# VectorE applies mean and inverse deviation to the rows ahead of each feed-forward, and every step has a new place

## The diff under test

`ffn_norm` moves from ScalarE to VectorE: one instruction subtracts the mean and multiplies by the inverse deviation, with two scalars per row. GpSimd's `power` ends after the power for this norm; the negated mean and the shift are made only for the gate's norm. In the last pass no product of gate and up is on GpSimd any more (two were), so ScalarE's copies of their up halves go too. One block of the third pass has its product with C moved within GpSimd's list; their number there stays. All slots are new; the diff of `SLOT` is cut to the steps around the normalisation.

```diff
@@ -102,7 +102,7 @@
                   (0, 0, 1, 1),
                   (1, 1, 0, 0, 0, 0, 0, 1),
                   (0, 0, 1, 1),
-                  (0, 0, 1, 1))
+                  (0, 0, 0, 0))
 
@@ -124,7 +124,7 @@
 
 C_ON_POOL = ((1, 1, 0, 0, 0, 1, 0, 1),
              (0, 0, 0, 0, 0, 0, 1, 0),
-             (1, 0, 1, 0, 0, 1, 0, 0),
+             (0, 0, 1, 0, 0, 1, 1, 0),
...
-    "gate_power": (-120, -95, 163, 210, 444, 483),
+    "gate_power": (-112, -106, 187, 215, 431, 485),
-    "ffn_stats": (78, 131, 198, 277, 340, 387, 462, 539, 749),
+    "ffn_stats": (78, 141, 201, 269, 341, 390, 464, 575, 735),
-    "ffn_aggr": (79, 132, 202, 279, 340, 394, 463, 555, 750),
+    "ffn_aggr": (78, 141, 204, 270, 344, 392, 471, 581, 745),
-    "ffn_power": (82, 136, 191, 273, 346, 405, 473, 658, 781),
+    "ffn_power": (60, 156, 203, 272, 360, 394, 480, 705, 767),
-    "ffn_norm": (80, 150, 210, 281, 350, 398, 469, 575, 685),
+    "ffn_norm": (86, 150, 208, 279, 355, 397, 473, 594, 760),
-    "turn_x": (79, 142, 213, 276, 340, 394, 475, 589, 676),
+    "turn_x": (78, 144, 201, 276, 344, 391, 460, 609, 720),
-    "keep_xt": (90, 152, 213, 285, 358, 415, 478, 590, 704),
+    "keep_xt": (88, 159, 214, 281, 362, 404, 478, 581, 752),
-    "add_y": (78, 131, 198, 271, 334, 385, 459, 531, 717),
+    "add_y": (77, 139, 198, 268, 335, 386, 459, 572, 683),
-    "route_w": (220, 291, 483, 609, 750),
+    "route_w": (221, 289, 485, 608, 771),
...
@@ -873,14 +873,6 @@
                                              bias=shift[0][:, t:t + 1], scale=rstd[0][:, t:t + 1]).then_inc(gate_ready, 1)
                 nc.scalar.preload_act_table_set("exp_and_others")
 
-            def ffn_norm(p):
-                act.wait_ge(shift_ready[1], p + 1)
-                if p >= 2:
-                    full(act, ("turn_x", p - 2))
-                for i, t in enumerate(tiles(p)):
-                    nc.scalar.activation(xn[:, p % 2, i, :], xs[:, TT * batch(p) + t, :], ACT.Identity,
-                                         bias=shift[1][:, i:i + 1], scale=rstd[1][:, i:i + 1]).then_inc(ffn_normed, 1)
-
             def keep_xt(p):
                 if p >= 2:
                     for kind in ("gate", "up"):
@@ -959,8 +951,6 @@
                         seed_y(p)
                     elif kind == "gate_silu":
                         gate_silu(p)
-                    elif kind == "ffn_norm":
-                        ffn_norm(p)
                     elif kind == "keep_xt":
                         keep_xt(p)
                     elif kind == "keep_up":
@@ -1048,6 +1038,14 @@
                 if p >= 1:
                     dve.wait_ge(ffn_normed, tiles_before(p))
                 stats(1, 0, TT * batch(p) + tiles(p)[0], len(tiles(p)))
+
+            def ffn_norm(p):
+                dve.wait_ge(rstd_ready[1], p + 1)
+                if p >= 2:
+                    full(dve, ("turn_x", p - 2))
+                for i, t in enumerate(tiles(p)):
+                    nc.vector.tensor_scalar(xn[:, p % 2, i, :], xs[:, TT * batch(p) + t, :], mv[1][:, i, 0:1],
+                                            rstd[1][:, i:i + 1], ALU.subtract, ALU.mult).then_inc(ffn_normed, 1)
 
             def silu(p, j):
                 n = first_group(p) + j
@@ -1158,6 +1156,8 @@
                         ffn_stats(p)
                     elif kind == "ffn_aggr":
                         aggregate(1, len(tiles(p)), tiles_before(p))
+                    elif kind == "ffn_norm":
+                        ffn_norm(p)
                     elif kind == "top2":
                         top2(p)
                     elif kind == "route_w":
@@ -1212,6 +1212,8 @@
                 pool.wait_ge(var_ready[which], times + 1)
                 nc.gpsimd.tensor_tensor(rstd[which][:, 0:n], ve[which][:, 0:n], half[:, 0:n], ALU.pow)\
                     .then_inc(rstd_ready[which], 1)
+                if which:
+                    return
                 nc.gpsimd.tensor_tensor(nmean[which][:, 0:n], mv[which][:, 0:n, 0], minus[:, 0:n], ALU.mult)\
                     .then_inc(rstd_ready[which], 1)
                 pool.wait_ge(rstd_ready[which], 2 * times + 2)
```

More of the change, by code:

```diff
@@ L135 @@
 SLOT = {
[L136 to L152, removed]
[3 rows of a table removed]
-    "c_pool": (-53, -43, -43, -43, -43, -8, -8, 25, 25, 25, 25, 25, 25, 25, 117, 117, 144, 144, 155, 155, 155, 168,
[3 rows of a table removed]
-    "seed_y": (-59, 102, 154, 222, 278, 342, 420, 459, 551),
-    "sum_half": (51, 72, 86, 129, 174, 210, 235, 266, 281, 306, 337, 380, 412, 435, 487, 504, 592, 638),
@@ L162 @@
-    "gate_y": (51, 75, 124, 128, 185, 197, 230, 265, 317, 332, 366, 381, 443, 451, 498, 518, 591, 699),
-    "gate_stats": (-112, -28, 157, 217, 420, 478),
-    "gate_aggr": (-111, -28, 170, 217, 425, 479),
-    "gate_power": (-120, -95, 163, 210, 444, 483),
-    "gate_silu": (-97, -45, 183, 228, 438, 486),
-    "turn_y": (72, 131, 212, 268, 315, 385, 453, 553, 662),
-    "add_y": (78, 131, 198, 271, 334, 385, 459, 531, 717),
-    "ffn_stats": (78, 131, 198, 277, 340, 387, 462, 539, 749),
-    "ffn_aggr": (79, 132, 202, 279, 340, 394, 463, 555, 750),
@@ L171 @@
-    "ffn_power": (82, 136, 191, 273, 346, 405, 473, 658, 781),
-    "ffn_norm": (80, 150, 210, 281, 350, 398, 469, 575, 685),
-    "turn_x": (79, 142, 213, 276, 340, 394, 475, 589, 676),
-    "keep_xt": (90, 152, 213, 285, 358, 415, 478, 590, 704),
-    "route": (227, 278, 476, 613, 712),
-    "top2": (218, 288, 478, 590, 750),
-    "route_exp": (217, 293, 484, 610, 723),
-    "route_w": (220, 291, 483, 609, 750),
-    "gate": (82, 105, 114, 123, 154, 156, 169, 180, 213, 228, 230, 230, 241, 245, 249, 269, 278, 278, 287, 293, 299,
-             299, 311, 325, 346, 350, 372, 385, 407, 410, 433, 433, 480, 480, 487, 488, 498, 500, 500, 554, 607, 616,
-             618, 634, 723, 726, 737, 746),
@@ L182 @@
[L182 to L200, removed]
@@ L201 @@
-    "down": (133, 134, 212, 212, 274, 297, 326, 385, 385, 404, 471, 472, 574, 577, 672, 773),
-    "add_down": (145, 215, 285, 317, 354, 403, 416, 476, 559, 660, 766, 814),
+    "make_a": (-30,),
+    "constants": (-118,),
+    "conv": (-112, -105, -70, -55, -51, -36, 3, 9, 28, 37),
+    "conv_silu": (-112, -111, -65, -37, -19, 4, 37, 39, 54, 58),
+    "conv_u": (-18, 11, 45, 47, 52, 68),
+    "project_x": (-105, -37, 29, 165, 287),
+    "keep_x": (-111, -10, 58, 195, 296),
+    "project_dt": (-87, -36, 48, 197, 293),
@@ new lines @@
+    "dt_abs": (-84, -3, 60, 205, 314),
+    "dt_exp": (-84, 19, 78, 207, 319),
+    "dt_more": (20, 20, 86, 210, 321),
+    "dt_ln": (-77, 30, 78, 218, 334),
+    "lost": (-84, -43, 72, 205, 326),
+    "log": (-83, -23, 72, 228, 361),
+    "delta": (-56, -10, 76, 233, 362),
+    "delta_u": (-39, -8, 76, 237, 362),
+    "times_b": (-102, -98, -91, -84, -78, -75, -6, 4, 8, 11, 32, 52, 59, 61, 92, 94, 103, 111, 134, 149, 163, 165,
[3 rows of a table added]
+    "c_pool": (-84, -40, -40, -40, -40, -2, -2, 27, 27, 27, 27, 27, 27, 27, 105, 105, 105, 105, 161, 161, 161, 189,
[3 rows of a table added]
@@ new lines @@
+    "seed_y": (-85, 79, 139, 200, 269, 356, 398, 462, 557),
+    "sum_half": (20, 57, 108, 128, 149, 174, 217, 261, 286, 310, 349, 373, 411, 437, 492, 536, 591, 610),
+    "gate_y": (59, 74, 113, 131, 185, 191, 246, 267, 323, 330, 374, 386, 447, 450, 504, 543, 565, 665),
+    "gate_stats": (-105, -22, 161, 216, 420, 477),
+    "gate_aggr": (-94, -19, 165, 217, 428, 478),
+    "gate_power": (-112, -106, 187, 215, 431, 485),
+    "gate_silu": (-42, -26, 180, 231, 440, 486),
+    "turn_y": (63, 130, 196, 273, 314, 374, 446, 586, 699),
@@ new lines @@
+    "add_y": (77, 139, 198, 268, 335, 386, 459, 572, 683),
[5 more added lines that the diff above has]
+    "keep_xt": (88, 159, 214, 281, 362, 404, 478, 581, 752),
+    "route": (210, 279, 460, 629, 750),
+    "top2": (221, 286, 477, 601, 760),
@@ new lines @@
+    "route_exp": (220, 286, 485, 620, 753),
+    "route_w": (221, 289, 485, 608, 771),
+    "gate": (80, 103, 103, 124, 144, 156, 162, 169, 212, 212, 220, 235, 235, 239, 241, 257, 276, 280, 288, 291, 296,
+             308, 315, 322, 350, 351, 369, 373, 408, 422, 422, 428, 463, 466, 492, 497, 508, 513, 534, 536, 643, 645,
+             666, 666, 760, 760, 778, 778),
+    "tanh": (100, 104, 115, 142, 162, 164, 175, 194, 225, 229, 232, 241, 243, 249, 251, 273, 281, 286, 301, 305, 321,
+             330, 338, 346, 368, 372, 379, 395, 422, 436, 439, 448, 481, 485, 488, 490, 495, 501, 525, 527, 588, 624,
+             635, 654, 755, 759, 780, 786),
@@ new lines @@
+    "silu": (104, 111, 126, 141, 165, 170, 176, 198, 223, 231, 232, 243, 243, 248, 254, 277, 288, 293, 300, 305, 325,
+             328, 337, 346, 368, 377, 381, 399, 427, 438, 447, 452, 479, 481, 489, 493, 498, 504, 526, 530, 604, 653,
+             670, 682, 682, 682, 682, 682),
+    "up": (80, 112, 125, 132, 158, 163, 171, 175, 201, 213, 224, 234, 238, 242, 255, 255, 286, 287, 289, 291, 305,
```

(14 more changed lines are left out.)

## The computation

```python
def _layernorm(x, axis=-1, eps=1e-05):
    m = jnp.mean(x, axis=axis, keepdims=True)
    v = jnp.var(x, axis=axis, keepdims=True)
    return (x - m) / jnp.sqrt(v + eps)

def step(state, xs):            # in the mixer, over 256 tokens
    d_t, B_t, C_t, u_t = xs
    dA = jnp.exp(d_t[..., None] * A)
    state = state * dA + (d_t * u_t)[..., None] * B_t[:, None, :]
    y_t = jnp.einsum('ben,bn->be', state, C_t)
    return (state, y_t)
# after the scan: y = (y + D * u) * silu(z)

# L0 feed-forward:  (silu(x @ w_gate.T) * (x @ w_up.T)) @ w_down.T
# L1 feed-forward:  sum over the best two experts e of
#                   weights[:, e] * ((silu(x @ w1[e]) * (x @ w3[e])) @ w2[e])

x = x + _L0_xattn_ref(ctx_1024, _layernorm(x), ...)
x = x + _L0_ffn_ref(_layernorm(x), ...)
x = x + _L1_xattn_ref(ctx_1024, _layernorm(x), ...)
x = x + _L1_ffn_ref(_layernorm(x), ...)
```

## The kernel as it stood

| | before |
|---|---|
| median of three runs | 366.78 us |
| the profiled execution's own time | 371.45 us |
| its span in the profile | 368.6 us |
| mean granted TensorE clock | 0.949 |
| TensorE busy | 322.0 us, 87% |
| VectorE busy | 287.1 us, 78% |
| GpSimd busy | 273.8 us, 74% |
| ScalarE busy | 262.2 us, 71% |

### Its profile

How to read it: one execution, slowest core, us unless ns; L and a number is a source line. 1 busy time by engine, 2 the same in 40 slices (tenths; PEclk the granted TensorE clock), 3 DMA queues, 4 the chain that set the end, 5 groups by cost and what they waited for, 6 DMA issues and landing times.

```text
span 368.6 us, 5571 instructions
## 1 busy us (share of the span) xinstructions
PE 322.0 (87%) x1700; PEld 217.1 (59%) x1700; DVE 287.1 (78%) x402; ACT 262.2 (71%) x561; POOL 273.8 (74%) x212
## 2 busy tenths in 40 slices
PE   3877498649988989599889999999999999999996
PEld 2642143237666647345664667778877756776765
DVE  1170998899989979869998789989999779966130
ACT  2499998877756989868765889854687786743271
POOL 0117999999999999789974999999999467331211
PEclk9989599858999999889989999999999999999999
DMA  7369756963874530018332530078230114000000
GB/s 227 115 159 227 307 110 152 318 259 98 193 145 108 121 106 17 1 33 196 87 86 57 122 102 15 2 167 153 54 76 11 29 30 115 2 15 17 0 14 14
DMA packets 33437, 37.42 MB, mean 102 GB/s; under 512 B 3288, under 2 KB 31896, under 8 KB 32640
## 3 DMA queue, kind: packets, MB, share of 16 engines
q1 hardware_dynamic: 33120, 36.81, 38.7%
q10 hardware_dynamic: 288, 0.26, 0.3%
HBM read 18.97 MB, written 1.31 MB: 55 GB/s over the span
## 4 chain that ended last, share of the span: by engine, by line
PE 23%; POOL 19%; issue 8%; DVE 4%; ACT 4%; POOLq 0%; ACTq 0%; DVEq 0%
POOL ring L1184 9%; PE gen L696 8%; PE gen L727 4%; POOL ring L1197 4%; PE hp L696 3%; POOL hid L1204 3%; PE yps L645 2%; PE gen L716 2%; DVE ring L993 1%; ACT upc L921 1%; ACT hp L847 1%; POOL rstd L1213 1%; POOL val L508 1%; POOL val L503 1%; POOL val L518 1%
## 5 line engine op out<-in xcount | busy, mean ns | idle before, releaser
L1184 POOL TENSOR_TENSOR ring<-spread,bcrep 128x1024 f32<-128x1024 f32 (+2 forms) x72 | 151.4, 2118 | 4.5 <-DMA spread<-val 3.7
L847 ACT ACTIVATE hp<-spread,par 128x256 f32<-128x256 f32 (+2 forms) x288 | 115.5, 443 | 25.0 <-DVE ring L1000 16.3
L993 DVE TENSOR_TENSOR_SCAN hp<-hp,ring 128x1024 f32<-128x1024 f32 (+2 forms) x53 | 104.3, 1968 | 3.5 <-POOL ring L1184 2.0
L696 PE MATMUL gen<-w,xnt 128*128 128x352 f32 x216 | 74.1, 484 | 6.5 <-ACT upc L921 4.1
L1204 POOL TENSOR_TENSOR hid<-th,upc 128x352 f32<-128x352 f32 (+1 forms) x25 | 26.2, 1052 | 47.5 <-ACT upc L921 27.8
L696 PEld LDWEIGHTS gen<-w,xnt 128*128 128x128 f32 x216 | 39.7, 195 | 32.1 <-ACT upc L921 6.2
L1000 DVE TENSOR_TENSOR ring<-hp,bcrep 128x1024 f32<-128x1024 f32 (+1 forms) x53 | 56.0, 1057 | 0.8
L993 DVE TENSOR_TENSOR_SCAN ring<-hp,ring 128x1024 f32<-128x1024 f32 x19 | 43.3, 2282 | 3.9 <-ACT hp L847 3.9
L1197 POOL TENSOR_TENSOR ring<-ring,bcrep 128x1024 f32<-128x1024 f32 x19 | 44.7, 2356 | 0.0
L613 PE MATMUL gen<-ctxt,hid 128*128 128x512 f32 (+1 forms) x64 | 31.7, 658 | 12.9 <-DVE hid L1123 7.7
L727 PE MATMUL gen<-w,hid 128*128 128x256 f32 x176 | 39.9, 381 | 0.1
(11 more groups left out here) (118 smaller groups left out, 399.3 us busy)
## 6 DMA issues: line engine op xcount, KB each, us to landing
spread<-val SPq DMA_DIRECT2D x112, 128.0 KB, 2.3
bcrep<-bc_rows SPq DMA_DIRECT2D x32, 256.0 KB, 6.5
w<-w_t SPq DMA_DIRECT2D x3, 1408.0 KB, 8.7
spread<-val SPq DMA_DIRECT2D x32, 64.0 KB, 2.0
xs<-x SPq DMA_DIRECT2D x2, 512.0 KB, 7.5
wg<-w_gate_t SPq DMA_DIRECT2D x1, 1024.0 KB, 5.1
wu<-w_up_t SPq DMA_DIRECT2D x1, 1024.0 KB, 6.9
wd<-w_down_t SPq DMA_DIRECT2D x1, 1024.0 KB, 9.0
```

The source lines that it names most:

```text
L696: last = nc.tensor.matmul(ps[:, 0:EC], tokens(p)[:, k, i * P:(i + 1) * P], w[:, k, EC * c:EC * (c + 1)], start=(k == 0), stop=(k == KX - 1))
L847: ins = nc.scalar.activation(states(hp[k % 2][:], p, n)[:, m, :], spread[:, g, 0, h, 0:n], ACT.Exp, scale=aneg[:, a:a + 1])
L993: nc.vector.tensor_tensor_scan(by_b if c_on_pool(k) else tile, tile, by_b, 0.0, ALU.mult, ALU.add)\
L1184: ins = nc.gpsimd.tensor_tensor(to, spread[:, g, 1, h, 0:n].unsqueeze(1).to_broadcast([P, NM, n]), rows_bc(p, 0), ALU.mult)
```

## A guess before measuring

GpSimd and VectorE were taken to bound 60 to 150 us, TensorE 230 us nearly to the end. Gains of 1.3, 0.2 and 1.0 us, 2.5 off 366.78, gave 364.3; 0.4 back for waits made 364.7 us, range 360.5 to 368.6.

## Timing with the edit

Slower: a run takes 2.4% more time than it did.

| | before | after |
|---|---|---|
| median | 367.98 us of 6 runs (366.72 to 370.1) | 377.69 us of 6 runs (375.56 to 378.57) |
| ratio | | 1.0236, 95% interval 1.0195 to 1.0276 |
| profiled execution's own time | 371.45 us | 375.6 us |
| span in the profile | 368.6 us | 373.7 us |
| TensorE busy | 322.0 us | 318.1 us |

The kernel became 2.4% slower, about 8.7 us by the ratio. The profiled execution of the kernel before (371.45 us) was slower than all of its six runs and that of the changed kernel one of its faster ones, so the two traces show only 5.1 us of that. TensorE's mean granted clock is no cause of it: 0.949 before and 0.954 after.

What follows compares the result with a forecast made beforehand.

Steps and rivals of the forecast that it cites:

- Waits that the new order makes: Whole kernel: 0.4 us given back for waits that the new order may make, raising 364.3 to 364.7 us.
- Each application between 214 and 427 ns: VectorE's 16 normalisations, priced from a tensor_scalar of twice the width (427 ns): 3.4 to 6.8 us in all.
- VectorE's load: Before 280 us: VectorE, nearly full, is loaded in return, one reason only half of GpSimd's 2.7 us is kept.
- GpSimd's relief: Before 280 us, six or seven passes: about 2.7 us of GpSimd time taken away, half kept, 1.3 us.
- The last pass's products on VectorE: At the end: two VectorE products of 395 ns replace both ScalarE copies and the GpSimd product; 1.0 us goes.
- The last normalisation: Last pass, variance to normalised rows: loses 0.4 us of GpSimd, partly hidden by other TensorE work; 0.2 us gained.
- The way to slower that was named: VectorE may inherit ScalarE's 11.7 us wait for GpSimd; half, less gains, gives 370.2 us; slower by over 0.2%: 0.22.

## Afterwards

### Why the prediction was wrong

Forecast were 364.7 us (360.5 to 368.6) and faster; measured were 377.69 us against 367.98, 2.4% slower. The main cause is the new places of the steps, which make TensorE wait for other steps than the normalisation. With the new places, and with VectorE's normalisation freed of its waits for GpSimd and cut to 8 of 256 columns, the kernel still lost 1.65% (1.09 to 2.21), about 6.1 us; with the new places and the normalisation left on ScalarE it lost 3.07%. The second cause is that VectorE's new operation waits for whatever GpSimd is running: with a form of it that has no such wait (it writes a running result per row as well, and other values than the plain one) the changed kernel lost 1.55% instead of 2.36%, so 0.8%, some 3 us, are these waits.

TensorE's waits, added up over each whole profile from the listed waits, tell the two apart. "Freed" stands for the form without the wait for GpSimd:

| places, normalisation | span us | waits for normalised rows us | all other waits us |
|---|---|---|---|
| old, ScalarE (the kernel before) | 368.6 | 5.1 | 38.4 |
| new, VectorE (the kernel after) | 373.7 | 8.4 | 43.6 |
| new, ScalarE | 375.6 | 9.4 | 41.4 |
| new, VectorE freed | 371.3 | 6.4 | 42.6 |
| new, VectorE freed, 8 columns | 370.9 | 5.9 | 43.2 |
| old, VectorE freed | 371.0 | 9.5 | 39.3 |
| old, VectorE | 393.1 | 22.7 | 43.7 |

All rows with the new places also have the last pass's products on VectorE. The last row shows that other waits can grow as well when everything comes 27 us late, so the rows without waits for GpSimd are the ones to compare.

In the kernel after, 5.2 us of the added waits are for other steps and 3.3 us for normalised rows. With the wait for GpSimd gone and 8 columns left, the rows account for 0.8 us and the other steps for 4.8: the place of the normalisation itself costs little there. Two waits stand out and grow in every kernel with the new places: those for GpSimd's product with C (`ring`) and those of the experts' gate and up products for VectorE's step after the activation (`th`). In the kernel before:

```profile
PE gen L665 <- ACT xn L881: 5.1, 2, 4.7
PE yps L645 <- POOL ring L1197: 1.7, 3, 0.8
PE gen L696 <- DVE th L1057: 1.3, 3, 0.7
```

With the new places, VectorE freed, 8 columns:

```profile
PE gen L666 <- DVE xn L1048: 5.9, 1, 5.9
PE yps L646 <- POOL ring L1199: 4.7, 4, 2.9
PE gen L697 <- DVE th L1057: 4.3, 5, 2.5
```

With the old places, VectorE freed:

```profile
PE gen L666 <- DVE xn L1048: 9.5, 5, 4.9
PE yps L646 <- POOL ring L1199: 1.6, 4, 0.8
PE gen L697 <- DVE th L1057: 1.3, 3, 0.7
```

- **Waits that the new order makes, put at 0.4 us.** This is the step that failed. What is left at the new places without the waits for GpSimd is 5.7 us (full width) and 6.1 us (8 columns) of loss, with 4.2 and 4.8 us more of TensorE's waits for other steps. The prediction took the durations of what moved and treated the new slots as neutral. TensorE idled 19.8 us instead of 14.6 from 60 to 150 us and had 24 more matmuls to do after 322 us (262 against 238), 4.3 us of work, on the engine that bounds the end. How much the places cost depends on the form beside them: 3.07% with ScalarE's normalisation, 0.35 points (1.55% against 1.2%, within the noise) with VectorE's freed form, which at the old places loses by another wait, 4.4 us more for normalised rows. The profile before did not show how the new order would fill TensorE's queue, and a range of 4 us on either side was too sure for a change that re-places every step.
- **Each application between 214 and 427 ns, 6.8 us in all at most.** Undisturbed it was right: the median is 412 ns. The sum was not: 11.9 us, because in five of the seven pairs one operation ran into GpSimd's, up to 2535 ns for one. This wait is the second step that failed: the prediction had no term for it. The row of a tensor_scalar that the estimate came from had run once, early, with GpSimd idle; from 60 to 150 us, where three of the new pairs stand, GpSimd had been busy 88.46 of 90 us. Both rows were at hand, and the prediction did not ask what two full engines do to each other.
- **VectorE's load, for which the sum only halved GpSimd's gain.** As a load the 16 operations cost little: 9.3 us of such work put into the kernel before, with nobody waiting for it, cost 0.64% (2.4 us); at the new places, cutting them from 8.0 to 3.9 us gained nothing that can be measured.
- **GpSimd's relief, 1.3 us kept.** GpSimd's busy time fell by 4.2 us, the last pass's two products among it. No run takes this relief alone, so whether any of it was kept is not shown; TensorE's largest wait for normalised rows between 60 and 150 us is not shorter by it (4.7 us before, 5.9 after).
- **The last pass's products on VectorE, 1.0 us off the chain.** This held. In the kernel before, from the end of the last gate or up product to the start of the transposes took 2.31 us (358.24 to 360.55); after it took 1.28 us, by these pieces of the chain (start us, us, what):

```profile
364.35 0.47 ACT th L896
...
365.16 0.40 DVE hid L1070
...
365.60 0.55 PE gen L707 x3
```

- **The last normalisation, 0.2 us.** It came off the path: VectorE had done it at 349.3 us, and TensorE took it up only at 353.2 us.
- **The way to slower that was named**, that VectorE inherits ScalarE's 11.7 us of waiting for GpSimd's power, did not happen: VectorE waited 2.4 us. The wait that did happen is one for GpSimd's unrelated work, and no row of a single engine shows it in advance.

What the engine alone does depends on where it is put. At the old places VectorE's normalisation made the kernel 7.45% slower, 27 us, and the freed form 1.2%, so 23 us of the 27 were waits for GpSimd. The new places avoid most of them (the 16 operations take 11.9 us, and 25.6 at the old places), and there VectorE is, if anything, the better engine for it (2.36% over the kernel before against 3.07% with ScalarE, intervals that overlap). But against the kernel before, the order that makes room for VectorE costs more than what the move takes away. The parts cannot simply be added: at the old places the freed form cost 4.4 us, 2.4 of them by the load alone (0.64%), and 4.4 of its 5.3 us of added waits are for normalised rows, which there stand in VectorE's queue behind scans; at the new places it cost 5.7 us, and only 1.3 us of added waits are of that kind. Which slots make the waits for `ring` and `th` longer was not isolated, and some waits fell with the new places (for the copies of the up products from 4.1 us to 0.5 in the kernel after).

The Trainium skill bears on the wait: "SBUF — State Buffer", section "Who interferes with whom", says that VectorE's tensor_scalar, though not the form that also writes out its accumulator, can run in a mode that uses the pair of SBUF ports shared with GpSimd, that the pair is held for a whole instruction, and that whichever engine is first makes the other wait. The traces show no ports, but VectorE's side of it: the plain form took 390 to 2586 ns, ended with GpSimd's operation (112.62 and 112.47 us) and took 390 ns where it started first, and the form with the accumulator took 514 to 541 ns with GpSimd as busy as before. That GpSimd waits in its turn is not shown clearly: its operation behind VectorE's took 2.44 us, and 2.36 is the mean of its like in the kernel before.

### What to carry to other kernels

Before work is moved to VectorE, ask whether its operation can run beside GpSimd: where GpSimd's queue is full, a float32 tensor_scalar from SBUF to SBUF like this one is priced by GpSimd's operation (2.4 us here), not by its own 0.41 us. A slower form that does not wait (0.53 us and 0.08 for the extra read) was cheaper by 23 us at the old places; as written here it does not yield the same values, so it measures the wait and is not yet a replacement. And when a change re-places every step, forecast the order apart from the operations and give it a wide range: here more of TensorE's added waits were for other steps (5.2 us) than for the rows whose engine changed (3.3 us).

### What the runs showed of the hardware that was not expected

- A VectorE tensor_scalar of 128x256 float32 with two scalars per row took 390 to 414 ns undisturbed and up to 2586 ns beside GpSimd's tensor_tensor of 128x1024. A pair of them can lose to two GpSimd operations in a row: 3.84 us for 0.8 us of work, with GpSimd's own operations at 2.34 and 2.39 us.
- The same operation asked for a running result too took 535 ns (514 to 541) and an extra read of 82 ns, and was not disturbed once in 48 instances over three kernels.
- TensorE's granted clock differed between kernels with nearly the same busy time. In the slice from 70 to 80 us the kernel before shows 0.67 with 3.62 us busy, and the kernel after 0.50, the lower of the two levels (1.2 GHz) for the whole slice, with 3.34 us busy. Idle time within the slice alone does not set it: with VectorE's normalisation at the old places TensorE was busy there for 1.44 us only and also shows 0.67. The slice of the kernel after:

```profile
70.00:80.00 10.00, 3.34 (x20) 1.66 (x12) 9.30 (x13) 9.91 (x14) 8.36 (x6) 0.50 0.72 287
```
